# Four score gathers and one load moved across a stage boundary of a graph network kernel

## The chip, the cores and the metric

The kernel runs on one core of a Trainium2 chip. The metric is the device time of one execution in microseconds (us), as the median of several executions. Engines are named as in the profile: PE is TensorE, DVE is VectorE, ACT is ScalarE, POOL is GpSimd, SP is SyncE.

## The reference, cut to what matters

The network has four layers over 512 nodes with 512 channels and 8192 edges (`src`, `dst`). The change lies in the first one, a sparse attention with 8 heads:

```python
z = _ln(x, ln1_g, ln1_b)
q, k, v = (z @ Wq + bq), (z @ Wk + bk), (z @ Wv + bv)      # each reshaped to (L, H, D)
scores = jnp.einsum('ehd,ehd->eh', q[row], k[col]) * scale + bias
m = jax.ops.segment_max(scores, row, num_segments=L)
p = jnp.exp(scores - m[row])
ssum = jax.ops.segment_sum(p, row, num_segments=L)
alpha = p / ssum[row]
out = jax.ops.segment_sum(alpha[:, :, None] * v[col], row, num_segments=L)
```

Here `row` is `src` and `col` is `dst`. Later layers are a graph attention pair, a residual layer and an edge network; they are the same in both kernels.

## The kernel before, in words

Stage A, `attention_scores` (up to L532). PE computes q, k, v and all 512 x 512 x 8 scores. SP stores the scores to `s_dram` in four parts (L286). In the meantime POOL issues 64 indirect DMAs (`row_dram<-rows_in`, L312), which scatter each edge's bias, src and dst to its place in the order of src, in `row_dram`. At the end of the stage the products of edge features with a weight are made for the first 16 of 64 edge tiles, four tiles at a time (k = 0 to 3): PE multiplies, ACT copies PSUM to one half of the two-half buffer `ec` (L455), SP stores that half to `ec_dram` (L292). ACT's copy k waits until the store k - 2 has left its half. Ahead of store k = 2, SP waits for all scatters and loads `row_dram` back as `rows_s` (L290). From it DVE makes `pair_f` (L393), `pair_i` (L396), `dst_s` and `src_local`; `pair_i` is the address of each edge's score in `s_dram`.

Stage B, `attention_edges` (up to L866), works on 70 tiles of 128 sorted edges.
- POOL issues 70 gathers of scores in five groups of 14 (`s<-s_dram,pair_i`, L612), and after them 70 gathers of rows of v (`wA<-v_dram,dst_s`, L617) into a ring of 12 buffers.
- DVE and PE first make one-hot matrices of all tiles, count edges and transpose (L625, L630, L782, L789); ACT copies the transposes (L708) after it has split the first edge features, which SP loads at the stage's start (L592, ACT L704). ACT then copies the counts (L712).
- Then a loop over the five groups (`for g ...` on DVE, ACT and PE): DVE waits for the gathers of group g, adds the bias (L637) and makes arguments (L645); ACT takes the exponentials (L738); PE sums them (L832). Between the groups the same engines make the edge-feature products of the 48 other edge tiles (PE L143, L818, L822; ACT L725, L731; SP store L598). ACT's program has the last product copies (L731) ahead of the exponential of group 4.
- From the sums comes a bound for each node (L663 to L683), it is brought back to the edges (PE L850, DVE L688, L690), ACT takes p (L765), and the value loop begins: DVE multiplies gathered v rows by p (L697), PE sums them by node (L861, L862). POOL's gather t of v waits until DVE has used gather t - 12.

Of the kernel before, what the change touches and what calls it, by code (L numbers as in the profile page):

```python
# [12 lines left out]
F32 = mybir.dt.float32  # L13
# [4 lines left out]
ALU = mybir.AluOpType  # L18
ACT = mybir.ActivationFunctionType
AX = mybir.AxisListType  # L20
Offset = bass.IndirectOffsetOnAxis

P = 128
# [3 lines left out]
NT = N // P  # L27
CT = C // P
ET = E // P
ST = ET + 2 * NT - 2  # L30
PAIRS = ST // 2
ROW = 10
EARLY = 16
H0, D0 = 8, 64
HID = 1024
HT = HID // P
# [172 lines left out]
def attention_scores(cx, st):  # L209
# [3 lines left out]
    tmp = ExitStack()  # L213
    Q, R, Z = 4, 4, 8
    with ExitStack() as first:
# [9 lines left out]
    eaT = cx.sb("eaT0", [P, 2, Q * P], F32R, tmp)  # L225
    ea = cx.sb("ea0", [P, EARLY, EA], F32, tmp)
    Wcf = cx.sb("Wcf", [P, C], F32, tmp)
# [20 lines left out]
    s_vmm, s_qk, s_smm = (cx.sem("s0_" + n) for n in ("vmm", "qk", "smm"))  # L248
    s_wc, s_wch, s_wcl, s_ea, s_ohf, s_hi, s_lo, s_used, s_eatr, s_eaT, s_ecmm, s_ecout = (
        cx.sem("s0_" + n) for n in ("wc", "wch", "wcl", "ea", "ohf", "hi", "lo", "used", "eatr", "eaT", "ecmm", "ecout"))  # L250
    s_rows, s_pairf, s_node = (cx.sem("s0_" + n) for n in ("rows", "pairf", "node"))
    s_qk_out = [cx.sem("s0_qk_out_act"), cx.sem("s0_qk_out_dve")]
    s_ev = [cx.sem("s0_ev_act"), cx.sem("s0_ev_dve")]
    s_st = st["s_st"]
# [6 lines left out]
    s_dram = st["s_dram"].rearrange("(n p c) h -> p n c h", n=NT, p=P)  # L261
# [3 lines left out]
    @block.sync  # L265
    def _(sp):
        sp.dma_start(cx.src_i[:], io["src"].rearrange("(p t) -> p t", p=P)).then_inc(s_src, 16)
        sp.dma_start(cx.dst_i[:], io["dst"].rearrange("(p t) -> p t", p=P)).then_inc(s_in, 16)
        sp.dma_start(bias[:], io["edge_attr_8"].rearrange("(p t) h -> p t h", p=P)).then_inc(st["s_bias"], 16)
        sp.wait_ge(s_blank_set, 3)  # L270
        sp.dma_start(st["row_dram"].rearrange("(p t) f -> p t f", p=P), blank[:]).then_inc(st["s_blank"], 16)
        for i, name in enumerate(("L0_gnn_ln1_g", "L0_gnn_ln1_b", "L0_gnn_bq", "L0_gnn_bk")):
            sp.dma_start(cols[:, i, :], col(io[name], CT), allow_slow_non_contiguous=True).then_inc(s_small, 16)
        sp.dma_start(bv[:], row_b(io["L0_gnn_bv"])).then_inc(s_small, 16)
        sp.wait_ge(s_v, NT)
        sp.dma_start(v_dram, v[:]).then_inc(st["s_vout"], 16)
        sp.wait_ge(split.s_done, 3 * CT)
        sp.wait_ge(st["s_vout"], 16)
        sp.wait_ge(st["s_blank"], 16)
        for k in range(2):  # L280
            sp.dma_start(Wcf[k * EA:(k + 1) * EA, :], io["L3_gnn_W1"][2 * C:2 * C + EA, :]).then_inc(s_wc, 16)
        sp.dma_start(ea[:], io["edge_attr_64"].rearrange("(p t) f -> p t f", p=P)[:, 0:EARLY]).then_inc(s_ea, 16)
        for n in range(NT):
            sp.wait_ge(s_ev[0], (n + 1) * H0 // 2)
            sp.wait_ge(s_ev[1], (n + 1) * H0 // 2)
            sp.dma_start(s_dram[:, n], stage[:, n % 2]).then_inc(s_st[n % 2], 16)  # L286
        for k in range(EARLY // Q):
            if k == EARLY // Q - 2:
                sp.wait_ge(st["s_scatter"], 16 * ET)
                sp.dma_start(st["rows_s"][:], st["row_dram"].rearrange("(p t) f -> p t f", p=P)).then_inc(s_rows, 16)  # L290
            sp.wait_ge(s_ecout, 2 * (k + 1))
            sp.dma_start(ec_dram[:, Q * k:Q * (k + 1)], ec[:, k % 2]).then_inc(st["s_ec"][k % 2], 16)  # L292

    @block.gpsimd
    def _(pool):
        order_pool(pool, order)
        pool.memset(blank[:, :, 0:H0], -1e30).then_inc(s_blank_set, 1)
        pool.memset(blank[:, :, H0:H0 + 1], -1.0).then_inc(s_blank_set, 1)
        pool.memset(blank[:, :, H0 + 1:ROW], 0.0).then_inc(s_blank_set, 1)
        pool.iota(iota_i[:], pattern=[[1, N]], base=0, channel_multiplier=0).then_inc(s_iota, 1)  # L300
        order_places(pool, order)
        pool.memset(hsel[:], 0.0).then_inc(s_hsel, 1)
        pool.memset(cx.ident[:], 0.0).then_inc(s_ident, 1)
        pool.memset(cx.half_pi[:], HALF_PI)
        pool.wait_ge(s_ident, 1)
        pool.affine_select(out=cx.ident[:], in_=cx.ident[:], compare_op=ALU.not_equal, fill=1.0, base=0,
                           pattern=[[-1, P]], channel_multiplier=1).then_inc(s_ident, 1)
        pool.wait_ge(s_col, 3)
        pool.wait_ge(order.sem["row"], 1)
        pool.wait_ge(st["s_blank"], 16)  # L310
        for t in range(ET):
            pool.indirect_dma_start(st["row_dram"], Offset(ap=row_i[:, t:t + 1], axis=0), rows_in[:, t, :], None  # L312
                                    ).then_inc(st["s_scatter"], 16)

    @block.vector
    def _(dve):
# [39 lines left out]
        for u in range(1, NT * H0, 2):  # L356
            n, h = u // H0, u % H0
# [35 lines left out]
        dve.scalar_tensor_tensor(out=st["pair_f"][:], in0=src, scalar=float(N), in1=dst, op0=ALU.mult, op1=ALU.add  # L393
                                 ).then_inc(s_pairf, 1)
        dve.wait_ge(s_pairf, 1)
        dve.tensor_scalar(st["pair_i"][:], st["pair_f"][:], 0.0, None, ALU.max)  # L396
        dve.tensor_copy(st["dst_s"][:], dst)
        dve.tensor_tensor(st["src_local"][:], src, st["tile_node"][:], ALU.subtract)

# [136 lines left out]
def attention_edges(cx, st):  # L536
# [6 lines left out]
    tmp = ExitStack()  # L543
    R, V, M, Q, Z = 4, 12, GUARD_M, 4, 8
    GROUPS = [range(lo, lo + 14) for lo in range(0, ST, 14)]
    SUMS = [range(0), range(0), range(EARLY, 40), range(40, 60), range(60, ET)]
    bound_tiles = [range(lo, min(lo + 32, ST)) for lo in range(0, ST, 32)]
    rows_s, pair_i, dst_s, src_local = (st[n] for n in ("rows_s", "pair_i", "dst_s", "src_local"))
    s = cx.sb("s", [P, ST, H0], F32, tmp)
    diff = cx.sb("diff", [P, ST, H0], F32, tmp)  # L550
    p = cx.sb("p", [P, ST, H0], F32, tmp)
    top = st["top"]
# [26 lines left out]
             "lo", "used_e", "tr", "eaT", "ecmm", "ecout", "eamm", "mean", "s", "diff", "arg", "w", "summed", "sum",  # L579
             "total", "expo", "cand", "best", "bound", "bhi", "blo", "back", "d2", "d3", "p", "lf", "pv", "used")  # L580
    sem = {n: cx.sem("s1_" + n) for n in names}
    s_sg = [cx.sem(f"s1_sg{i}") for i in range(len(GROUPS))]
    s_vg = [cx.sem(f"s1_vg{i}") for i in range(V)]
    ps = cx.ps
    sum_psum = ps[:, 7, 0:NT * M * H0].rearrange("p (n c) -> p n c", n=NT)
# [19 lines left out]

    @block.gpsimd
    def _(pool):
        for i in st["s_st"]:
            pool.wait_ge(i, 16 * NT // 2)
        for g, tiles in enumerate(GROUPS):  # L610
            for t in tiles:
                pool.indirect_dma_start(s[:, t, :], None, st["s_dram"], Offset(ap=pair_i[:, t:t + 1], axis=0)  # L612
                                        ).then_inc(s_sg[g], 16)
        for t in range(ST):
            if t >= V:
                pool.wait_ge(sem["pv"], t - V + 1)
            pool.indirect_dma_start(vg[:, t % V, :], None, st["v_dram"], Offset(ap=dst_s[:, t:t + 1], axis=0)  # L617
                                    ).then_inc(s_vg[t % V], 16)
# [1328 lines left out]
def build_program(nc, io):  # L1947
    with ExitStack() as stack:
        cx = Ctx(nc, io, stack)
# [13 lines left out]
        st = {}  # L1963
# [9 lines left out]
        with ExitStack() as graph:  # L1973
            cx.cnt = cx.sb("cnt", [P, NT, N], F32, graph)
            cx.pen = cx.sb("pen", [P, NT, N], F32, graph)
            cx.rcount = cx.sb("rcount", [P, N], F32, graph)
            cx.ea_mean = cx.sb("ea_mean", [P, N], F32, graph)
            with ExitStack() as layer0:
                st["rows_in"] = cx.sb("rows_in", [P, ET, ROW], F32, layer0)
                st["row_i"] = cx.sb("row_i", [P, ET], I32, layer0)  # L1980
                st["words"] = cx.sb("words", [P, 4], I32, layer0)
                st["top"] = cx.sb("top", [P, H0], F32, layer0)
                st["tile_node"] = cx.sb("tile_node", [P, ST], F32, layer0)
                st["rows_s"] = cx.sb("rows_s", [P, ST, ROW], F32, layer0)
                for name, dt in (("pair_f", F32), ("pair_i", I32), ("dst_s", I32), ("src_local", FP16)):
                    st[name] = cx.sb(name, [P, ST], dt, layer0)
                for name in ("Wch", "Wcl"):
                    st[name] = cx.sb(name, [P, C], F32R, layer0)
                with ExitStack() as products:
                    st["parts0"] = cx.sb("parts0", [P, 8 * C], F32R, products)  # L1990
                st["ec"] = cx.sb("ec0", [P, 2, 4, C], F32, layer0)
                attention_scores(cx, st)
                attention_edges(cx, st)
            attention_out(cx, st)
            with ExitStack() as layer1:
                h1 = cx.sb("h1", [P, NT * H1 * W_], F32, layer1)
                h2 = cx.sb("h2", [P, NT * H1 * W_], F32, layer1)
                gat(cx, st, "g1", gat1_weights(cx), CT, cx.xT, h1, h2, io["L1_gnn_a_src1"], io["L1_gnn_a_dst1"],
                    io["L1_gnn_b1"], st["s_w2"], 16, cx.x)
                gat(cx, st, "g2", cx.wB[:].rearrange("p (k n) -> p k n", k=HT), HT, gat_output(h1), h2, h1,  # L2000
                    io["L1_gnn_a_src2"], io["L1_gnn_a_dst2"], io["L1_gnn_b2"], st["s_w3"], 16, None)
                gat_out(cx, st, gat_output(h2))
            residual_layer(cx, st)
# [27 lines left out]
```

## Time and profile before

| | |
|---|---|
| median of 3 runs | 1152.72 us (1151.48 to 1152.76) |
| the profiled execution | 1152.03 us, span 1150.0 us |
| PE / DVE / ACT / POOL busy | 969.2 / 757.2 / 628.7 / 434.8 us |
| mean granted TensorE clock | 0.923 |

The span is the time from the first to the last instruction of the profile; about 2 us of the execution lie around it. Times in the rows are in us from the start of the span. Stage A takes it up to about 105, stage B up to about 304. The page's chain of work that ended last covers only the end of the program, so what sets the end of stages A and B has to be read from the waits and the order of time at their ends.

### The profile page before, as it was taken

To read this page: it belongs to the slowest core of one execution; us is meant where nothing else is said; L and a number is where in the kernel's file an instruction comes from. 1 tells how busy PE (TensorE), PEld (TensorE's weight loads), DVE (VectorE), ACT (ScalarE), POOL (GpSimd) and SP (SyncE) were. 2 spreads that over 40 slices of the span, in tenths; PEclk is the share of its full clock that TensorE was granted. 3 is DMA by queue.
4 is the path that set the end of the run, shared out by engine and by line. 5 is a ranking of instruction groups with operands and counts; after the bars stand their busy time and mean duration, and the time that the engine had idled before them with its cause. 6 is when DMAs were issued, how large, how long until landed. Compare 5 with 4: busy or idle time off the path is not lost. (4 is left out here: it accounts for less than half of the span.)

```text
span 1150.0 us, 12961 instructions
## 1 busy us (share of the span) xinstructions
PE 969.2 (84%) x4365; PEld 748.7 (65%) x4365; DVE 757.2 (66%) x1473; ACT 628.7 (55%) x820; POOL 434.8 (38%) x360
## 2 busy tenths in 40 slices
PE   2978878799779788897987898779999999999963
PEld 2745366555467577686865776567877887877742
DVE  6575964565466578458855555557787788787756
ACT  2473376111135246544732443589889888888651
POOL 5775777777200000000000000775665676662020
PEclk8988988799899898999898898889999999999986
DMA  6168145966500240100032205798877877883001
GB/s 218 41 251 321 45 168 208 335 194 191 153 4 1 81 176 1 38 1 1 1 115 63 79 1 195 138 173 219 164 141 142 162 152 135 157 158 56 1 27 37
DMA packets 60848, 136.29 MB, mean 119 GB/s; under 512 B 17280, under 2 KB 17280, under 8 KB 58112
## 3 DMA queue, kind: packets, MB, share of 16 engines
q0 software_dynamic: 28320, 52.54, 24.7%
q1 hardware_dynamic: 29840, 77.89, 19.1%
q10 hardware_dynamic: 2640, 5.24, 1.3%
q8 instruction: 27, 0.44, 0.2%
q14 instruction: 21, 0.17, 0.0%
HBM read 105.60 MB, written 30.05 MB: 118 GB/s over the span
## 5 line engine op out<-in xcount | busy, mean ns | idle before, releaser
L1672 POOL DMA_INDIRECT wB<-xa_dram,src_i x64 | 110.1, 1721 | 510.5 <-DMA xa_dram<-xab 425.0
L193 PE MATMUL ps<-parts 128*128 128x512 f32 x792 | 192.8, 404 | 29.3 <-DVE parts L180 27.9
L193 PEld LDWEIGHTS ps<-parts 128*128 128x128 f32 x792 | 153.6, 196 | 68.7 <-issue 19.6
L1834 PE MATMUL ps<-oh,m_hl 128*128 128x512 f32 x512 | 124.7, 396 | 1.1 <-DVE m_hl L1747 1.1
L1681 POOL DMA_INDIRECT wB<-xb_dram,dst_i x64 | 105.7, 1652 | 23.4 <-issue 19.2
L1834 PEld LDWEIGHTS ps<-oh,m_hl 128*128 128x128 f32 x512 | 93.9, 188 | 20.5 <-DVE m_hl L1747 2.0
L143 PE MATMUL ps<-W2h,hh 128*128 128x512 f32 x256 | 101.5, 397 | 3.3 <-DVE hl L1736 3.3
L143 PE MATMUL ps<-W2l,hh 128*128 128x512 f32 x256 | 101.1, 395 | 0.0
L143 PE MATMUL ps<-W2h,hl 128*128 128x512 f32 x256 | 100.9, 394 | 0.0
L861 PE MATMUL ps<-xT,local_f 128*128 128x512 f32 x140 | 79.3, 658 | 5.7 <-DVE xT L697 5.3
L612 POOL DMA_INDIRECT s<-s_dram,pair_i x70 | 70.6, 1008 | 30.8 <-issue 21.0
L617 POOL DMA_INDIRECT wA<-v_dram,dst_s x70 | 73.1, 1044 | 23.1 <-issue 16.1
L312 POOL DMA_INDIRECT row_dram<-rows_in,row_i x64 | 66.4, 1038 | 27.3 <-issue 19.2
L697 DVE TENSOR_TENSOR xT<-wA,p 128x512 f32<-128x512 f32 x70 | 48.2, 694 | 36.8 <-PE ps L862 18.4
L1736 DVE TENSOR_TENSOR hl<-ps,hh 128x512 fp32r<-128x512 f32 x64 | 44.3, 691 | 28.8 <-ACT hh L1776 27.6
L143 PEld LDWEIGHTS ps<-W2h,hh 128*128 128x128 f32 x256 | 49.0, 191 | 14.4 <-DVE hl L1736 3.0
L1713 DVE TENSOR_TENSOR wB<-ps,b_b 128x512 f32<-128x512 f32 x64 | 43.8, 684 | 21.7 <-PE ps L143 21.7
L1721 DVE TENSOR_TENSOR wA<-wB,q 128x1024 f32<-128x1024 f32 x32 | 39.4, 1232 | 24.8 <-ACT q L1790 24.7
L143 PEld LDWEIGHTS ps<-W2h,hl 128*128 128x128 f32 x256 | 48.9, 191 | 10.4
L143 PEld LDWEIGHTS ps<-W2l,hh 128*128 128x128 f32 x256 | 49.0, 191 | 10.2
L1771 ACT ACT_TABLE_LOAD x32 | 41.1, 1283 | 26.1 <-DVE wB L1713 25.7
L1822 PE MATMUL ps<-ident,wA 128*128 128x128 f32 x256 | 34.6, 279 | 19.7 <-DVE wA L1721 19.7
(352 smaller groups left out, 2067.3 us busy)
## 6 DMA issues: line engine op xcount, KB each, us to landing
ec_dram<-ec SPq DMA_DIRECT2D x16, 1024.0 KB, 4.3
wB<-ec_dram SPq DMA_DIRECT2D x32, 512.0 KB, 6.3
s_dram<-wB SPq DMA_DIRECT2D x4, 2048.0 KB, 7.4
wB<-in_L_gnn_W_dram SPq DMA_DIRECT2D x4, 2048.0 KB, 12.2
wA<-in_L_gnn_W_dram SPq DMA_DIRECT2D x2, 2048.0 KB, 10.2
wB<-in_L_gnn_W_dram SPq DMA_DIRECT2D x1, 4096.0 KB, 15.2
wA<-in_L_gnn_W_dram SPq DMA_DIRECT2D x3, 1024.0 KB, 11.8
wA<-in_L_gnn_Wfc_dram SPq DMA_DIRECT2D x1, 2048.0 KB, 19.9
```

The source lines that it names most:

```text
L143: m = pe.matmul(out, lhsT, rhs, start=(k == 0), stop=(k == len(pairs) - 1))
L193: m = pe.matmul(self.ps[:, bank + n, :], a[:, i % 2, 0, cols], b[:, i % 2, 1, :], start=first and j == 0, stop=last and j == 2)
L312: pool.indirect_dma_start(st["row_dram"], Offset(ap=row_i[:, t:t + 1], axis=0), rows_in[:, t, :], None).then_inc(st["s_scatter"], 16)
L612: pool.indirect_dma_start(s[:, t, :], None, st["s_dram"], Offset(ap=pair_i[:, t:t + 1], axis=0)).then_inc(s_sg[g], 16)
L617: pool.indirect_dma_start(vg[:, t % V, :], None, st["v_dram"], Offset(ap=dst_s[:, t:t + 1], axis=0)).then_inc(s_vg[t % V], 16)
L697: dve.tensor_tensor(pv[:, t % R, :].rearrange("p (h d) -> p h d", h=H0), vg[:, t % V, :].rearrange("p (h d) -> p h d", h=H0), p[:, t, :].u ...
L861: pe.matmul(out, one_hot, pv[:, t % R, :], start=False, stop=False)
L1672: pool.indirect_dma_start(g[:, k % G, u, :], None, st["xa_dram"], Offset(ap=cx.src_i[:, B * k + u:B * k + u + 1], axis=0), compute_op=ALU. ...
L1681: pool.indirect_dma_start(g[:, b % G, u, :], None, st["xb_dram"], Offset(ap=cx.dst_i[:, B * b + u:B * b + u + 1], axis=0), compute_op=ALU. ...
L1713: dve.tensor_tensor(x2[:, 1 - r, u, :], ps[:, 2 + u, :], b2[:], ALU.add).then_inc(sem["x2"], 1)
L1736: dve.tensor_tensor(hl[:, r, u].rearrange("p c e -> p (c e)"), ps[:, u, :], hh[:, r, u].rearrange("p c e -> p (c e)").bitcast(F32), ALU.su ...
L1834: m = pe.matmul(ps[:, 4 + c, :], a[:, 1 - r, u, c * P:(c + 1) * P], oh[:, 1 - r, u, :], start=False, stop=False)
```

## The change

SP loads `rows_s` ahead of store k = 1 of the products and not ahead of store k = 2. POOL, at the end of its program of stage A, waits for the score stores and for `pair_i`, and issues the first four of the 70 gathers of scores there. Stage B has the other 66, and no wait ahead of them. The tile `s` is allocated for both stages.

```diff
+AHEAD = 4
...
         for k in range(EARLY // Q):
-            if k == EARLY // Q - 2:
+            if k == 1:
                 sp.wait_ge(st["s_scatter"], 16 * ET)
                 sp.dma_start(st["rows_s"][:], st["row_dram"].rearrange("(p t) f -> p t f", p=P)).then_inc(s_rows, 16)
             sp.wait_ge(s_ecout, 2 * (k + 1))
...
         for t in range(ET):
             pool.indirect_dma_start(st["row_dram"], Offset(ap=row_i[:, t:t + 1], axis=0), rows_in[:, t, :], None
                                     ).then_inc(st["s_scatter"], 16)
+        for i in st["s_st"]:
+            pool.wait_ge(i, 16 * NT // 2)
+        pool.wait_ge(s_pairi, 1)
+        for t in range(AHEAD):
+            pool.indirect_dma_start(st["s"][:, t, :], None, st["s_dram"], Offset(ap=st["pair_i"][:, t:t + 1], axis=0)
+                                    ).then_inc(st["s_sg"], 16)
...
-        dve.tensor_scalar(st["pair_i"][:], st["pair_f"][:], 0.0, None, ALU.max)
+        dve.tensor_scalar(st["pair_i"][:], st["pair_f"][:], 0.0, None, ALU.max).then_inc(s_pairi, 1)
...
-    s_sg = [cx.sem(f"s1_sg{i}") for i in range(len(GROUPS))]
+    s_sg = [st["s_sg"]] + [cx.sem(f"s1_sg{i}") for i in range(1, len(GROUPS))]
...
-        for i in st["s_st"]:
-            pool.wait_ge(i, 16 * NT // 2)
         for g, tiles in enumerate(GROUPS):
-            for t in tiles:
+            for t in tiles[AHEAD:] if g == 0 else tiles:
                 pool.indirect_dma_start(s[:, t, :], None, st["s_dram"], Offset(ap=pair_i[:, t:t + 1], axis=0)
                                         ).then_inc(s_sg[g], 16)
```

## Rows read from the trace of the kernel before

**Rows 1.** The waits, 99 to 300: engine line, waited for, us in total, times, longest.

```profile
DVE s L637 <- DMA s<-s_dram,pair_i: 15.1, 3, 12.6
```

**Rows 2.** Order of time at group 4: start, us, engine line op out<-in, count, [idle before <-releaser].

```profile
200.34 2.11 ACT L731 ACTIVATE ec<-ps 128x1024 f32<-128x1024 f32 x2 [0.20 <-PE ps L143]
...
200.98 0.28 DVE L637 TENSOR_TENSOR s<-s,rows_s 128x112 f32<-128x112 f32 x1 [12.59 <-DMA s<-s_dram,pair_i]
...
202.99 0.95 ACT L738 ACTIVATE xT<-pen 128x896 bf16<-128x896 f32 x1 [0.54 <-DVE pen L645]
```

**Rows 3.** The end of stage A in order of time.

```profile
95.45 3.54 SPq L292 DMA_DIRECT2D ec_dram<-ec  x2
...
96.11 1.28 POOL L312 DMA_INDIRECT row_dram<-rows_in,row_i  x1 [0.30 <-issue]
...
99.80 0.32 SPq L290 DMA_DIRECT2D rows_s<-row_dram  x1
...
102.82 1.94 ACT L455 ACTIVATE ec<-ps 128x1024 f32<-128x1024 f32 x2 [0.91 <-DMA ec_dram<-ec]
...
103.64 0.28 DVE L393 SCALAR_TENSOR_TENSOR pair_f<-rows_s 128x70 f32<-128x70 f32 x1 [6.37 <-DMA rows_s<-row_dram]
103.95 0.20 DVE L396 TENSOR_SCALAR pair_i<-pair_f 128x70 int32<-128x70 f32 x1
...
106.48 0.82 DVE L625 TENSOR_TENSOR local<-iota_h,src_local 128x640 bf16<-128x640 f16 x1 [1.94 <-PEq L69]
```

**Rows 4.** The closing of stage A by engine: ns min/median/max, first and last start.

```profile
L532 POOLq DRAIN  x1: 21847/21847/21847, 80.8 to 80.8; - x1
...
L532 SPq DRAIN  x1: 123/123/123, 105.2 to 105.2; - x1
```

**Rows 5.** DMA issues: out<-in, queue, count, KB each, median us to landing.

```profile
ec_dram<-ec SPq DMA_DIRECT2D x16, 1024.0 KB, 4.3
...
wB<-in_edge_attr_dram SPq DMA_DIRECT2D x1, 1536.0 KB, 7.2
s<-s_dram,pair_i POOLq DMA_INDIRECT x70, 2.3
...
rows_s<-row_dram SPq DMA_DIRECT2D x1, 350.0 KB, 3.8
```

**Rows 6.** Order of time where the value loop begins, on DVE and POOL.

```profile
214.90 2.49 DVE L697 TENSOR_TENSOR xT<-wA,p 128x512 f32<-128x512 f32 x4
...
215.86 1.15 POOL L617 DMA_INDIRECT wA<-v_dram,dst_s  x1 [2.04 <-DVE xT L697]
```

**Rows 7.** The line of the score gathers: ns min/median/max, first and last start.

```profile
L612 POOL DMA_INDIRECT s<-s_dram,pair_i x70: 940/947/1484, 107.2 to 197.8; - x70
```

**Rows 8.** Order of time on POOL: the fifth gather of scores.

```profile
112.64 0.95 POOL L612 DMA_INDIRECT s<-s_dram,pair_i  x1 [0.30 <-issue]
```

**Rows 9.** POOL's drains at three later closings (L866, L1030, L1842).

```profile
L866 POOLq DRAIN  x1: 22366/22366/22366, 281.8 to 281.8; - x1
...
L1030 POOLq DRAIN  x1: 34/34/34, 305.2 to 305.2; - x1
...
L1842 POOLq DRAIN  x1: 9269/9269/9269, 1040.7 to 1040.7; - x1
```

**Rows 10.** Order of time on POOL: the last gather ahead of L866's and L1842's drain.

```profile
294.03 0.95 POOL L617 DMA_INDIRECT wA<-v_dram,dst_s  x1 [0.30 <-issue]
...
1043.15 1.54 POOL L1681 DMA_INDIRECT wB<-xb_dram,dst_i  x1 [0.30 <-issue]
```

**Rows 11.** Order of time as stage B's work begins, on ACT and DVE.

```profile
113.77 0.63 ACT L704 ACTIVATE ea_hl<-wB 128x512 fp32r<-128x512 f32 x1 [9.01 <-DMA wB<-in_edge_attr_dram]
...
115.75 0.96 DVE L630 TENSOR_SCALAR xT<-iota_h,rows_s 128x512 bf16<-128x512 f16 x3 [1.22 <-PE ps L789]
```

**Rows 12.** Order of time where the group loop begins, on DVE and ACT.

```profile
144.95 0.27 DVE L637 TENSOR_TENSOR s<-s,rows_s 128x112 f32<-128x112 f32 x1 [2.03 <-DMA s<-s_dram,pair_i]
...
145.20 1.28 ACT L738 ACT_TABLE_LOAD   x1
```

More of the change, by code:

```diff
@@ L250, in attention_scores @@
         cx.sem("s0_" + n) for n in ("wc", "wch", "wcl", "ea", "ohf", "hi", "lo", "used", "eatr", "eaT", "ecmm", "ecout"))
-    s_rows, s_pairf, s_node = (cx.sem("s0_" + n) for n in ("rows", "pairf", "node"))
+    s_rows, s_pairf, s_pairi = (cx.sem("s0_" + n) for n in ("rows", "pairf", "pairi"))
     s_qk_out = [cx.sem("s0_qk_out_act"), cx.sem("s0_qk_out_dve")]
@@ L548, in attention_edges @@
     rows_s, pair_i, dst_s, src_local = (st[n] for n in ("rows_s", "pair_i", "dst_s", "src_local"))
-    s = cx.sb("s", [P, ST, H0], F32, tmp)
+    s = st["s"]
     diff = cx.sb("diff", [P, ST, H0], F32, tmp)
@@ L1984, in build_program @@
                 st["rows_s"] = cx.sb("rows_s", [P, ST, ROW], F32, layer0)
+                st["s"] = cx.sb("s", [P, ST, H0], F32, layer0)
                 for name, dt in (("pair_f", F32), ("pair_i", I32), ("dst_s", I32), ("src_local", FP16)):
```

## The prediction

> **What bounds the kernel now.** I read four views. The waits of stage B come first: DVE stands 12.6 us at one place for the gathers of scores [rows 1]. That looks as if POOL's gathers set the end of the group loop, so that starting them earlier pays one for one. The second view, the order of time at group 4, qualifies it: DVE gets its last group at 200.98, but ACT's last product copies end only at 200.34 + 2.11 = 202.45, and the exponential that stands behind them starts at 202.99 [rows 2]. ACT had 0.54 us to spare. Two chains end together there: POOL's gathers, and the chain from the opening of stage B over the one-hot loop and the count copies to the products, on DVE, PE and ACT. The second hangs on the moment the stage opens. The third view is the end of stage A in order of time [rows 3], the fourth the closing of its block by engine [rows 4]: the stage opens once the last engine has drained. That was SP, at 105.2 + 0.12 = 105.32; the first work follows at 106.48, 1.16 later [rows 3, 4]. POOL's drain ended at 80.8 + 21.85 = 102.65, although its last scatter ended at 96.11 + 1.28 = 97.39: there is a tail of 5.26 us, hidden so far.
>
> **The change, part by part.** *The load of rows ahead of store 1.* It stood behind store 1 on SP, issued at 95.45 + 3.54 - 0.32 = 98.67, and went out at 99.80, 0.8 us after SP was free, when the scatters had landed [rows 3]. The scatters are unchanged, so it goes out at 99.80 again: no gain in issue. It landed 3.8 us later, behind the megabyte of store 1. Without that store ahead of it, it lands sooner. Bounds: 3.8, and 2.3, the landing of a gather of scores, which carries almost no bytes [rows 5]. A store of 1024 KB takes 4.3 [rows 5], so 350 KB should take 2.3 + 0.34 x (4.3 - 2.3) = 3.0. I take that: landed at 102.8. The Trainium skill, page "DMA: Bandwidth & Descriptors", section "Anatomy of one DMA", fits 2.0 us plus the bytes over 436 GB/s for GpSimd's path, an estimate of 2.8 us, where the row here shows 3.8 behind a store. By the page the sum would be 0.2 us smaller, by the row 0.8 larger.
>
> *Store 1 behind the load.* It goes out at 99.80 + 0.32 = 100.12, 1.45 later. ACT's last copies already wait for its landing (0.91 us, start 102.82 [rows 3]); they start near 104.3 and end near 106.2, so SP issues store 3 and is drained at 106.8 and not 105.3. These 1.5 us cost nothing only because POOL comes later still (next); with that cover gone they are the price.
>
> *POOL's four gathers in stage A.* The score stores went out ahead of the first product store (95.45 [rows 3]), so POOL's wait for them is met. DVE needs 103.95 + 0.20 - 103.64 = 0.51 us from the rows to `pair_i` [rows 3]: 103.3. POOL follows some 0.3 us later, as its gather at 215.86 followed DVE's first product, which ended about 215.6 [rows 6]: 103.6. Four gathers of 0.95 with 0.30 between them [rows 7, 8] are 3 x 1.25 + 0.95 = 4.7 us: 108.3. Only the closing of the block is queued behind them on POOL, and all five engines wait for that.
>
> *The drain.* Three POOL drains follow indirect DMAs. The tails after the end of the last one: 5.26 us in stage A; 281.8 + 22.37 - 294.98 = 9.2 in stage B; 1040.7 + 9.27 - 1044.69 = 5.3 in the edge network [rows 9, 10]. With no indirect DMA in the stage a POOL drain takes 0.034 us (L1030 [rows 9]). No row shows a drain after four gathers only: bounds 0 and 9.2; I take 5.3, two of the three. POOL is drained at 113.6, with nothing beside it to cover the tail. Stage B opens 113.6 - 105.3 = 8.3 us later for every engine.
>
> *What stage B gives back.* First, the 0.54 us that ACT waited at group 4 [rows 2], plus 0.1 by which ACT instructions overlap: 0.65. Second, DVE stood 1.22 us for PE at 115.75, and PE for ACT, which had waited until 113.77 for edge features [rows 11]. Their load of 1536 KB took 7.2 us [rows 5]; it was issued at 113.77 - 7.2 = 106.5, on top of store 3, which can't have been issued before ACT's copies ended at 104.76. After the change store 3 is out of the way. I take 1.2 back, bounds 0 and 1.2. DVE's wait of 2.03 us for group 1 gives nothing: ACT's table load, behind the count copies, starts at 145.20, when DVE already has that group [rows 12], so this chain doesn't hang on gathers. The group loop ends 8.3 - 0.65 - 1.2 = 6.4 us later. Meanwhile POOL's fifth gather starts at 113.6 + (107.2 - 105.3) = 115.5; it was at 112.64 [rows 8]. Even the gathers come 2.9 us later, not 5.4 (112.64 - 107.2) earlier.
>
> *The value loop* takes the shift whole. POOL's ring of 12 was full and POOL stood 2.04 us until DVE's first product at 214.90 [rows 6]; now it waits longer, and the loop runs at the same pace from a start 6.4 us later. All later stages shift with it.
>
> Sum on the profiled execution: 1152.03 + 6.4 = 1158.4. The median lies 0.7 above that execution: **1159.1 us**, 0.55% slower.
>
> **The rivals.** Within 0.2% (2.3 us), about what a measurement of this kernel can tell, is no change.
>
> 1. *A long tail.* The drain takes 9.2 us as at the end of stage B: 3.9 more, 1163.0. For it: it is one of three values. Against it: it follows a row of 70 gathers of v, and the four here bring almost no bytes.
> 2. *A short tail.* It grows with the number of DMAs behind it, and after four is about half, 2.6 us: 1156.4. For it: the bounds lie at 0 and 9.2. Against it: 64 scatters and a thinner row of gathers in the edge network gave the same 5.3.
> 3. *The other side: no tail.* Four small gathers leave nothing to drain (0.034 us [rows 9]). POOL arrives at 108.3, stage B opens 3.0 later, less 0.65 and 1.2, is + 1.15: 1153.9, which is no change. It decides if POOL is drained before 109.5 (105.3 plus the bound of 2.3 plus the give-back of 1.85). POOL's 5.4 us are then spent by the three engines that waited for it.
> 4. *Faster.* POOL's gathers alone bind, and the opening of stage B doesn't matter: without a tail the fifth gather is at 108.3 + 1.9 = 110.2, 2.4 us early, 1150.3. It needs ACT slack that [rows 2] don't have. The Trainium skill, "DMA: Bandwidth & Descriptors", "Rules for kernel authors", says to issue a DMA early, compute, and wait late; by that rule this rival would hold. The trace agrees that the gathers are waited for, but the closing of the block is a wait that comes at once.
> 5. *The load doesn't do what the words say.* It isn't earlier in any case (99.80). If it lands after 3.8 us as before, all is 0.8 later, 1159.9: inside the forecast's own range.
>
> **How the numbers follow.** Forecast (tail about 5.3): 0.58, its own range 1157.0 to 1161.3, from the landing (- 0.7, + 0.8), long gathers among the four (up to 1.48 for 0.95 each [rows 7]) and a give-back between 0.65 and 1.85. Rival 1: 0.11; rival 2: 0.14; rival 3: 0.12; rival 4: 0.05. The range leaves out rival 4, rival 3 below its middle and the upper part of rival 1: 1154.0 to 1163.0. Faster 0.05, same 0.12, slower 0.83.
>
> **What would show it.** In the profile after: the load of rows at 99.8, store 1 near 100.1, POOL's first gather of stage A near 103.6 and the fourth's end near 108.3; a POOL drain at the closing of stage A that ends near 113.6, all others before it; DVE's first work of stage B near 114.8 and POOL's first gather there near 115.5; DVE's wait at group 4 shrunk from 12.6 to about 8.4, and ACT's exponential of group 4 near 209.4, behind its own copies and not behind DVE; the first product of the value loop near 221.3. I am wrong if POOL is drained before 109.5, or if that exponential starts before 205.

## The result, and the profile after

| | before | after |
|---|---|---|
| median | 1152.72 us (7 runs, 1144.28 to 1155.34) | 1159.26 us (7 runs, 1157.97 to 1160.70) |
| the profiled execution | 1152.03 us, span 1150.0 | 1159.64 us, span 1157.6 |
| mean granted TensorE clock | 0.923 | 0.924 |

The ratio is 1.0070, its 95% interval 1.0047 to 1.0092: slower by 0.7%. The forecast was 1159.1 us. Where the time went is read in the same order as before the change. Lines of the changed kernel are 1 to 7 higher than those of the kernel before.

The end of stage A in order of time, after; it answers to [rows 3]:

```profile
94.98 0.32 SPq L293 DMA_DIRECT2D ec_dram<-ec  x1
...
95.83 1.23 POOL L313 DMA_INDIRECT row_dram<-rows_in,row_i  x1 [0.30 <-issue]
...
99.35 0.32 SPq L291 DMA_DIRECT2D rows_s<-row_dram  x1
...
99.71 7.75 SPq L293 DMA_DIRECT2D ec_dram<-ec  x3
...
102.72 0.28 DVE L400 SCALAR_TENSOR_TENSOR pair_f<-rows_s 128x70 f32<-128x70 f32 x1 [5.78 <-DMA rows_s<-row_dram]
103.03 0.20 DVE L403 TENSOR_SCALAR pair_i<-pair_f 128x70 int32<-128x70 f32 x1
104.06 0.98 POOL L319 DMA_INDIRECT s<-s_dram,pair_i  x1 [7.00 <-DVE pair_i L403]
105.18 1.94 ACT L462 ACTIVATE ec<-ps 128x1024 f32<-128x1024 f32 x2 [3.72 <-DMA ec_dram<-ec]
...
107.84 0.94 POOL L319 DMA_INDIRECT s<-s_dram,pair_i  x1 [0.30 <-issue]
...
115.62 0.82 DVE L630 TENSOR_TENSOR local<-iota_h,src_local 128x640 bf16<-128x640 f16 x1 [12.01 <-PEq L70]
```

The closing of stage A by engine, after, with ns min/median/max and the start; it answers to [rows 4]:

```profile
L539 POOLq DRAIN  x1: 9207/9207/9207, 105.2 to 105.2; - x1
L539 SPq DRAIN  x1: 123/123/123, 107.5 to 107.5; - x1
```

POOL is drained last, at 105.2 + 9.2 = 114.4. Its fourth gather ended at 107.84 + 0.94 = 108.78, so the tail (the time from the end of POOL's last gather to the end of its drain) is 5.6 us, with nothing beside it. SP, last before, was done at 107.6. Stage B opens at 115.62; it was 106.48 [rows 3]: 9.14 us later.

As stage B's work begins, after; it answers to [rows 11]:

```profile
122.46 0.63 ACT L709 ACTIVATE ea_hl<-wB 128x512 fp32r<-128x512 f32 x1 [15.34 <-DMA wB<-in_edge_attr_dram]
...
124.70 0.35 DVE L635 TENSOR_SCALAR xT<-iota_h,rows_s 128x512 bf16<-128x512 f16 x1 [1.90 <-PE ps L794]
```

DVE's wait for PE, 1.22 us before, which the forecast had given back, is still there, and is 1.90. Group 4 of the score gathers, after, answers to [rows 2]:

```profile
202.66 0.94 POOL L617 DMA_INDIRECT s<-s_dram,pair_i  x1 [0.30 <-issue]
...
209.19 0.28 DVE L642 TENSOR_TENSOR s<-s,rows_s 128x112 f32<-128x112 f32 x1 [9.75 <-DMA s<-s_dram,pair_i]
209.36 1.94 ACT L736 ACTIVATE ec<-ps 128x1024 f32<-128x1024 f32 x2 [0.49 <-PE ps L144]
...
211.24 0.95 ACT L743 ACTIVATE xT<-pen 128x896 bf16<-128x896 f32 x1
```

ACT's exponential of group 4 stands right behind its own copies, with no wait, and starts at 211.24, where it was at 202.99 [rows 2]: 8.25 later. The value loop, after, answers to [rows 6]:

```profile
223.43 2.49 DVE L702 TENSOR_TENSOR xT<-wA,p 128x512 f32<-128x512 f32 x4
...
224.38 1.15 POOL L622 DMA_INDIRECT wA<-v_dram,dst_s  x1 [5.77 <-DVE xT L702]
```

The first product is 8.5 later, and POOL, its ring full, now stands 5.77 us and not 2.04. The closing of stage B by engine, after, answers to [rows 9]:

```profile
L871 POOLq DRAIN  x1: 22877/22877/22877, 289.9 to 289.9; - x1
...
L871 PEldq DRAIN  x1: 2482/2482/2482, 307.7 to 307.7; - x1
```

Stage B ends with POOL's drain at 312.8, before at 304.2: 8.6 later. The end of the span is 7.6 later. What changes in between is the length of the two stages behind stage B. They are, before (stretch and its length in us, busy times of PE, PE's weight loads, DVE, ACT and POOL, then granted clock, DMA share and GB/s):

```profile
304.20:393.40 89.20, 73.38 (x323) 58.47 (x323) 55.11 (x103) 36.72 (x62) 0.00 (x0) 0.94 0.10 30
393.40:483.00 89.60, 74.33 (x357) 63.85 (x357) 60.41 (x185) 47.70 (x83) 0.00 (x0) 0.89 0.23 83
```

and after:

```profile
312.80:404.40 91.60, 75.91 (x323) 60.63 (x323) 55.09 (x103) 36.73 (x62) 0.00 (x0) 0.93 0.11 29
404.40:490.40 86.00, 70.78 (x357) 60.62 (x357) 60.33 (x185) 47.81 (x83) 0.00 (x0) 0.94 0.23 86
```

The same instructions take 2.4 us more in the first, at nearly the same granted clock, and 3.6 less in the second, at 0.94 for 0.89 of it. No instruction of these two stages was changed, so I don't count these terms to the change. They are why one pair of spans can't be read to better than a few us, and why the experiments below are compared stage by stage beside their medians.

### The profile page after: what moved, and what is told of

The parts are those of the page before. It is cut to its first block and busy times, and to the rows that moved or that the text cites. A ratio compares the mean times of both kernels' runs of the same rounds, so it can differ in the third digit from the quotient of the medians.

```text
span 1157.6 us, 12961 instructions
## 1 busy us (share of the span) xinstructions
PE 968.1 (84%) x4365; PEld 747.8 (65%) x4365; DVE 757.8 (65%) x1473; ACT 628.5 (54%) x820; POOL 439.7 (38%) x360
## 5 line engine op out<-in xcount | busy, mean ns | idle before, releaser
L1677 POOL DMA_INDIRECT wB<-xa_dram,src_i x64 | 114.7, 1792 | 505.4 <-DMA xa_dram<-xab 423.8
L866 PE MATMUL ps<-xT,local_f 128*128 128x512 f32 x140 | 78.9, 655 | 5.3 <-DVE xT L702 4.4
L617 POOL DMA_INDIRECT s<-s_dram,pair_i x66 | 67.6, 1024 | 27.2 <-issue 19.8
```

The costliest lines, as they stand in the source:

```text
L866: pe.matmul(out, one_hot, pv[:, t % R, :], start=False, stop=False)
L1677: pool.indirect_dma_start(g[:, k % G, u, :], None, st["xa_dram"], Offset(ap=cx.src_i[:, B * k + u:B * k + u + 1], axis=0), compute_op=ALU. ...
```

## The experiments

Each kernel was timed beside the kernel before on the same chip; the ratio is against that.

### Which part costs: the load or the gathers

`rows_only` has the load ahead of store 1 and nothing else; `gathers_only` has the four gathers and leaves the load where it was.

```diff
-            if k == EARLY // Q - 2:
+            if k == 1:
```

> The kernel before with the load of rows ahead of store 1 and nothing else; POOL issues no gather in stage A. Theory (the tail of POOL's drain behind the four gathers is the cost): the tail stays hidden, stage B opens when SP is drained, about 107.5 and not 105.3 because store 1 is late, so 1.5 to 2.2 us slower than before, ratio 1.001 to 1.002. Rival (the order of load and store is the cost, the gathers are harmless): about 7 us slower, ratio 1.006.

> The changed kernel with the load of rows back in its old place ahead of store 2; the four gathers stay in stage A. Theory: POOL is drained 5 to 6 us after the fourth gather, at 115 to 116, and the kernel is 7 to 8 us slower than before, ratio 1.006 to 1.007. Rival (the order of load and store is the cost): no slower than before, ratio 1.000.

`rows_only`: 1152.22 us (10 runs), ratio 1.0019 (0.9993 to 1.0045). Its end of stage A:

```profile
102.65 0.28 DVE L393 SCALAR_TENSOR_TENSOR pair_f<-rows_s 128x70 f32<-128x70 f32 x1 [6.01 <-DMA rows_s<-row_dram]
...
105.05 1.94 ACT L455 ACTIVATE ec<-ps 128x1024 f32<-128x1024 f32 x2 [3.95 <-DMA ec_dram<-ec]
...
108.72 0.83 DVE L625 TENSOR_TENSOR local<-iota_h,src_local 128x640 bf16<-128x640 f16 x1 [5.17 <-PEq L69]
```

The rows land a microsecond earlier and nothing uses it; the copies wait 3.95 us for store 1, and SP, drained at 107.5, opens stage B 2.2 later than before. The exponential of group 4 is 1.8 late, at 204.83. On the whole kernel that can't be told from no change; the rival's 1.006 lies outside the interval.

`gathers_only`: 1158.93 us (6 runs), ratio 1.0075 (1.0050 to 1.0100), the whole loss of the change. SP was drained at 105.0, POOL at 115.0:

```profile
L539 SPq DRAIN  x1: 123/123/123, 104.9 to 104.9; - x1
L539 POOLq DRAIN  x1: 9207/9207/9207, 105.8 to 105.8; - x1
```

So the gathers cost, and the load is hidden behind them, as forecast.

### What the tail depends on: the number of gathers

`ahead1` and `ahead14` are the changed kernel with another count.

```diff
-AHEAD = 4
+AHEAD = 1
```

> The changed kernel with one gather ahead and not four. Theory with a tail of fixed length: POOL ends 3.8 us earlier, its drain about 110.7, so stage B opens 3.8 us earlier than in the changed kernel and the whole is 3.5 to 4 us slower than before, ratio 1.003. Rival (the tail grows with the number of gathers, 1.4 us each): POOL is drained at 106.4, SP sets the opening at 107.5, 1.5 to 2.2 us slower than before, ratio 1.0015.

> The changed kernel with the whole first group of 14 gathers ahead. Theory: ten more gathers of 1.25 us before the barrier, and a tail no longer than with four: stage B opens 9 to 12.5 us later than in the changed kernel, and the kernel takes 16 to 20 us more than before, about 1168 to 1172. Rival (the cost is one drain, whatever is ahead of it): 1159.

`ahead1`: 1155.62 us (10 runs), ratio 1.0048 (1.0029 to 1.0067). One gather, and its drain:

```profile
104.17 0.98 POOL L319 DMA_INDIRECT s<-s_dram,pair_i  x1 [6.95 <-DVE pair_i L403]
111.77 0.82 DVE L630 TENSOR_TENSOR local<-iota_h,src_local 128x640 bf16<-128x640 f16 x1 [8.04 <-PEq L70]
```

```profile
L539 POOLq DRAIN  x1: 6612/6612/6612, 103.9 to 103.9; - x1
```

The tail is 103.9 + 6.6 - (104.17 + 0.98) = 5.4 us after one gather, 5.6 after four. `ahead14` (one execution, 1175.98 us, span 1173.9) had this drain:

```profile
L539 POOLq DRAIN  x1: 18005/18005/18005, 110.8 to 110.8; - x1
```

Its last gather ended at 121.37 + 0.94 = 122.31, so the tail is 6.4 us. A price of 1.4 us for each gather is refuted: 1, 4 and 14 gathers give 5.4, 5.6 and 6.4. A small growth with the number is not, and `ahead14` took longer than the 1168 to 1172 us that were expected: its stage B opens some 14 us later than in the changed kernel, for ten gathers of 1.25, a first gather 1.05 later and a longer tail.

### What the tail is: a wait for landings, and in stage A more than that

`probe` is the kernel before with gathers nobody uses, by this function, in five later stages: 1, 4 and 16, then 4 with a wait for their landing behind them, and 4 with a wait for late work of the stage.

```diff
+def probe(cx, st, block, count, then=None):
+    @block.gpsimd
+    def _(pool):
+        for t in range(count):
+            pool.indirect_dma_start(st["scratch"][:, t, :], None, st["s_dram"], Offset(ap=cx.src_i[:, t:t + 1], axis=0)
+                                    ).then_inc(st["s_probe"], 16)
+        if then is not None:
+            pool.wait_ge(*then)
```

> The kernel before, with gathers whose data nobody uses put at the start of five later stages where POOL has nothing else, so that the closing drain of each shows the tail by itself, under other engines' work: 1 gather (stage after B), 4 (first graph attention), 16 (second), 4 and then a wait until they have landed (its output), 4 and then a wait for PE's first hidden-layer result, much later (residual layer). The drains don't show in the time. Theory with a fixed tail: drain ends 5.3 to 5.7 us after the last gather's end with 1, 4 and 16. Rival: it grows with the number (1.4, 5.6, over 20 us). Of the two with a wait: if the drain waits for landings or works off something in the background, it takes under 0.1 us after the late wait; if its length is its own, it takes about 5 us even then.

One execution, 1151.34 us. The drain after one gather (which ended at 308.22 + 0.94 = 309.16), and those behind the two waits:

```profile
L1042 POOLq DRAIN  x1: 5237/5237/5237, 308.0 to 308.0; - x1
```

```profile
L1509 POOLq DRAIN  x1: 371/371/371, 602.7 to 602.7; - x1
```

```profile
L1597 POOLq DRAIN  x1: 380/380/380, 648.6 to 648.6; - x1
```

The stages with four and with sixteen share a line:

```profile
L1456 POOLq DRAIN  x2: 8549/12306/16063, 399.8 to 493.3; - x2
```

One gather leaves a tail of 4.1 us, four 4.9 (the last ended at 403.48), sixteen 1.9 (507.43). Where POOL had waited for the landing first, the drain took 0.37 us, and wait and drain together 602.7 + 0.37 - (597.14 + 0.94) = 5.0, as the tail alone did in the stage with four. Behind a late wait it takes 0.38. The equal 5.3 to 5.7 that I expected of one, four and sixteen was wrong. In these stages the tail is the time until the DMAs have landed, and not a price of the drain.

At the end of stages A and B landing is only a part of it. In the changed kernel the fourth gather has landed 3.5 us after its start, at 107.84 + 3.5 = 111.3. Its time to landing:

```profile
DMA to landing us min/median/max: 3.5/3.5/3.5
```

and the core's DMA traffic from 111.4 to 114.4:

```profile
DMA packets 0, 0.00 MB, mean 0 GB/s; under 512 B 0, under 2 KB 0, under 8 KB 0
```

POOL's drain ends at 114.4 all the same, 3.1 us after the landing and with no DMA of the core under way. So it was before: SP's load of rows waits for all scatters and went out at 99.80 [rows 3], and the drain ended at 102.65 [rows 4], 2.9 us later. At the end of stage B, before, DVE used the last of the v gathers at 299.12:

```profile
299.12 0.69 DVE L697 TENSOR_TENSOR xT<-wA,p 128x512 f32<-128x512 f32 x1 [1.11 <-DMA wA<-v_dram,dst_s]
```

The drain ended 5.1 us after that, at 304.2. In `ahead14` the last gather has landed at 121.37 + 2.3 = 123.7 and the drain ends at 128.8, again 5.1 later. What POOL's drain waits for in this second part no run shows. The indirect DMAs since the drain before are 64 (2.9 us), 68 (3.1), 78 (5.1) and 140 (5.1), and the probes had at most 16, so it may grow with their number. The edge network speaks against a plain price for each: there it is 1043.15 + 5.6 = 1048.8 to 1050.0 [rows 9, 10], 1.2 us after 128.

`gathers_nodrain` is `gathers_only` with POOL's drain, both parts of it, taken out of the closing of stage A; the landings are still waited for, in stage B, where DVE uses them.

```diff
-    block = tmp.enter_context(nc.Block())
+    block = tmp.enter_context(nc.Block(no_gpsimd_drain=True))
```

> The kernel with the four gathers in stage A and the load in its old place, but the block of stage A is closed without POOL's drain. Theory (the barrier waits for the drain, and the drain for the landings of the gathers): POOL reaches the barrier right after its fourth gather, about 109.5, stage B opens about 110.7 and not 116.2, and the kernel is 3.5 us slower than before instead of 8, ratio 1.003; unless the drains of the second barrier (L69, L70) take the wait over, then it stays at 8. Rival (the gathers slow the kernel in another way than by the drain, as by traffic or by POOL's late start in stage B): it stays 7 to 8 us slower in either case.

1153.01 us (10 runs), ratio 1.0014 (0.9989 to 1.0038). The four gathers end at 109.09 + 0.94 = 110.03, and stage B opens a microsecond later:

```profile
109.09 0.94 POOL L319 DMA_INDIRECT s<-s_dram,pair_i  x1 [0.30 <-issue]
...
111.04 0.82 DVE L630 TENSOR_TENSOR local<-iota_h,src_local 128x640 bf16<-128x640 f16 x1 [6.18 <-PEq L70]
111.63 1.05 POOL L617 DMA_INDIRECT s<-s_dram,pair_i  x1 [1.60 <-POOLq L70]
```

That is 5.2 earlier than in `gathers_only` (116.23), and the median falls by 5.9 (from 1.0075 to 1.0014 of the kernel before, each on its own chip). So the drain is what the gathers cost. What is left is what the forecast's third rival described: POOL's four gathers, spent by all engines, with an opening 4.6 later than before and a time that can't be told from no change. The fourth rival is tested by it too. Without a tail and with the fifth gather at 111.63, a microsecond ahead of [rows 8], the kernel isn't faster, and the exponential of group 4 starts at 207.29, 4.3 later than before.

### What fewer gathers in stage B would be worth

`skip4` is the kernel before without the first four gathers in stage B; one plain load on SP fills their four tiles with other scores, so that it leaves out the right scores of these tiles; `skip4_swap` also puts ACT's exponential of group 4 ahead of its last product copies, and `swap` does that alone.

```diff
...
+        sp.dma_start(s[:, 0:4, :], st["s_dram"].rearrange("(q f) h -> q f h", q=P)[:, 0:4]).then_inc(s_four, 16)
...
-            for t in tiles:
+            for t in tiles[4:] if g == 0 else tiles:
...
```

```diff
-            if g == len(GROUPS) - 1:
-                products_out(ET // Q - 1)
             exponentials(g)
+        products_out(ET // Q - 1)
```

> The kernel before without the first four gathers of scores: these four tiles are filled by one plain load with other scores, so that work is left out and the output isn't the reference's. POOL's row of gathers thus ends 5.4 us earlier and stage B opens as before. Theory (ACT's product copies stand right behind, with 0.54 us to spare): 0.6 us faster, ratio 0.9995, no more than a measurement can tell. Rival (POOL's gathers alone bind the group loop, so that starting them early would have paid): 5.4 us faster, ratio 0.995.

> As the one without the first four gathers (the same work left out), and ACT takes the exponential of group 4 ahead of its last product copies. Theory (the two chains end together, and this removes both): ACT's exponential of group 4 starts near 200.2 and not 202.99, 2.8 us faster than before, ratio 0.9976. Rival (the copies don't bind, the chain ends elsewhere): no faster than without the swap.

> The kernel before, with one change: on ACT the exponential of group 4 stands ahead of the last product copies, and not behind them. Theory of two chains that end together at group 4: ACT's last copies (2.1 us) leave the path, the exponential starts right after DVE's group 4, which was at 200.98 before, so at about 202.3 and not at 202.99, unless the gathers land no earlier. Gain 0.5 to 0.7 us, ratio 0.9994 to 0.9996, which can't be told from no change. Rival: the opening of stage B alone sets the group loop; then the exponential starts 2 us earlier, near 201, ratio 0.998.

`skip4`: 1148.80 us (12 runs), ratio 0.9979 (0.9962 to 0.9996). `skip4_swap`: 1147.92 (12), 0.9967 (0.9950 to 0.9985). `swap`: 1149.66 (12), 0.9994 (0.9973 to 1.0015). So four gathers less, for next to nothing, are worth about 0.2%, 0.3% with the exchange; the change could hardly have earned more, and the 0.5% of `skip4`'s rival lies outside its interval. The exchange alone can't be told from no change: its exponential moved to 201.50, but the first product came at 213.63 and is, from a stage B opened at 105.21, as far from the opening as in the kernel before (108.42 us in both). The gain of `skip4` isn't to be seen at that point of its profiled execution either (216.47), so where its 0.2% arises stays open.

Group 4 in `skip4`:

```profile
194.54 0.94 POOL L614 DMA_INDIRECT s<-s_dram,pair_i  x1 [0.30 <-issue]
...
201.12 0.28 DVE L641 TENSOR_TENSOR s<-s,rows_s 128x112 f32<-128x112 f32 x1 [11.05 <-DMA s<-s_dram,pair_i]
```

POOL's last score gather starts 3.3 us earlier than in the kernel before (197.85), and DVE gets its group no earlier (201.12; 200.98 in [rows 2]). I had expected the whole of the lead to arrive. When it arrives goes with SP's product store just ahead of the gather (start of the store, start of the gather, DVE's start):

| kernel | last store ahead of it | last score gather | DVE has group 4 | gather to DVE |
|---|---|---|---|---|
| before | 191.44 | 197.85 | 200.98 | 3.1 |
| `swap` | 191.00 | 196.37 | 199.52 | 3.2 |
| `skip4_swap` | 191.63 | 193.68 | 200.50 | 6.8 |
| `skip4` | 193.46 | 194.54 | 201.12 | 6.6 |
| after | 201.09 | 202.66 | 209.19 | 6.5 |
| `gathers_only` | 201.90 | 203.44 | 208.77 | 5.3 |

A gather that starts over 5 us after a store of 1024 KB is used 3.1 us later, one within 2.1 us of it after 5.3 to 6.8. Six more kernels fit: `rows_only`, `swap_nodrain` and `swap_nodrain_b` have 3.1 at 5.2 us and more, `ahead1` 3.7 at 4.9, `gathers_nodrain` and `w1_late` 7.2 at 2.0 and 0.3. This fits gathers that queue behind the store's bytes; no kernel here moves the store alone, so it isn't shown. The Trainium skill, page "DMA: Bandwidth & Descriptors", section "Rules for kernel authors", says that DMAs issued from SP, ACT and GpSimd all run on the same 16 engines and interleave; the table fits that and doesn't prove it.

### The give-back that failed

`w1_late` is the changed kernel with the 2048 KB load of weights, which follows that of the edge features on SP, issued behind the first product store of stage B.

```diff
-        sp.dma_start(cx.wB[:, 0:CT * HID].rearrange("p (k n) -> p k n", k=CT), rows(io["L0_gnn_W1"])
-                     ).then_inc(st["s_w1"], 16)
         for k in range(EARLY // Q, ET // Q):
             sp.wait_ge(sem["ecout"], 2 * (k - EARLY // Q + 1))
             sp.dma_start(ec_dram[:, Q * k:Q * (k + 1)], ec[:, k % 2]).then_inc(st["s_ec"][k % 2], 16)
+            if k == EARLY // Q:
+                sp.dma_start(cx.wB[:, 0:CT * HID].rearrange("p (k n) -> p k n", k=CT), rows(io["L0_gnn_W1"])
+                             ).then_inc(st["s_w1"], 16)
```

> The changed kernel, with the 2048 KB load of the first weights of the edge network issued behind the first product store of stage B, and no longer right behind the load of the edge features. Theory: the forecast's give-back of 1.2 us failed because what the edge features' load competes with is that weight load, which follows it in every version, and not store 3. Then the edge features land in about 5 us and not in 6.8, DVE's wait for PE at 124.70 (1.90 us) shrinks by 1 to 1.9 us, and ACT's exponential of group 4 starts at 209.4 to 210.2 and not at 211.24; time about 1.0 to 1.8 us under the changed kernel, 1.0050 to 1.0065 of the kernel before. Rival: the load takes 6.8 us for its own size, or PE's start is held by something else; then the wait stays near 1.9 us, the exponential starts at 211.2 and the time is that of the changed kernel.

1166.06 us (6 runs), ratio 1.0126 (1.0094 to 1.0158). My theory fell, and the move did harm. The load of edge features, now alone, took as long as before:

```profile
wB<-in_edge_attr_dram SPq DMA_DIRECT2D x1, 1536.0 KB, 6.7
```

```profile
122.66 0.63 ACT L710 ACTIVATE ea_hl<-wB 128x512 fp32r<-128x512 f32 x1 [15.20 <-DMA wB<-in_edge_attr_dram]
...
124.78 0.89 DVE L636 TENSOR_SCALAR xT<-iota_h,rows_s 128x512 bf16<-128x512 f16 x2 [1.64 <-PE ps L795]
```

It takes 7.2 us on top of store 3 [rows 5], 6.8 beside the weights alone and 6.7 with neither; at most 0.5 us was ever to be had. The weights then went out among the product stores, and ACT's copies wait for those. ACT's waits for the stores, 114 to 225 (us in total, times, longest), in the changed kernel:

```profile
ACT ec L736 <- DMA ec_dram<-ec: 4.3, 3, 1.8
```

and in `w1_late`:

```profile
ACT ec L737 <- DMA ec_dram<-ec: 11.3, 3, 6.1
```

They grow by 7.0 us, and ACT's waits for PE at the same copies from 4.4 to 7.2. The first product of the value loop comes at 233.15, 9.7 later than in the changed kernel; the median is 6.8 higher (ratio 1.0126 for 1.0070).

### A version that beats both

`swap_nodrain` is the kernel before with the exchange on ACT and POOL's drain out of the closings of stages A and B; `swap_nodrain_b` has it out of stage B's alone.

> The kernel before with that exchange on ACT and with the wait of POOL's drain for its DMAs taken out of the closing of stage A and of stage B; the rest is as before. Stage A: POOL was drained at 102.65 and SP at 105.3, so nothing changes there. Stage B: POOL was drained at 304.2 and PE at 302.4, so the next stage opens 1.8 us earlier. Together with 0.5 to 0.7 from the exchange 2.3 to 2.5 us, ratio 0.9978 to 0.9980. Rival: the next stage's first work waits for something else that ends at the same time (a load or POOL's landed gathers), and only the exchange is left: 0.9995.

> The kernel before with the exchange on ACT and with the wait of POOL's drain for its DMAs taken out of the closing of stage B alone; stage A's closing is as before. In the kernel with both closings changed the rows load went out 2.7 us later than before, since the scatters had landed later, and stage B opened 2.3 us later. Theory: that was that execution's, and the closing of stage A has no part in the gain; stage B's own length shrinks from 199.3 us (the exchange alone) to 197.0 as there, and the ratio is 0.9971 to 0.9980 again. Rival: the scatters' late landing came with the missing wait in stage A; then this version is the better one, by up to 2.3 us, ratio 0.9955 to 0.9965.

`swap_nodrain`: 1147.41 us (12 runs), ratio 0.9971 (0.9953 to 0.9990). `swap_nodrain_b`: 1148.94 (12), ratio 0.9982 (0.9965 to 1.0000). From the first work of stage B to the first of the next stage, the kernel before takes 198.8 us, `swap` 199.3 and each of the two 197.0. PE is the last to end now, and the next stage opens 1.2 us after its drain. The two, with stage A's closing different, don't separate by their intervals, so I take the gain to be stage B's. Nor do their medians separate from that of `swap`: the 2.3 us are read in the stage's length alone; in both the profiled execution opened stage B late, at 108.0, and why isn't settled. Against the change asked about, `swap_nodrain` is 1.0% faster, a comparison through the kernel before.

## Why the prediction was right, and where a step was wrong

The mechanism held in the main: the gathers cost what the closing waits for, and the load is hidden. The median was met within 0.2 us, but that closeness is luck. The sum behind it was 2.2 us short at the end of stage B: 0.84 in the opening, 0.96 in the give-back (0.89 for 1.85), and 0.35 that came on top between ACT's exponential of group 4 and the stage's end. What closed the gap had nothing to do with the forecast.

- *The load of rows.* Forecast to go out at 99.8 and to land 3.0 us later. It went out at 99.35 (stage A ran 0.45 ahead) and DVE began 3.4 later. The Trainium skill, page "DMA: Bandwidth & Descriptors", section "Anatomy of one DMA", has a fit for GpSimd's path that gives an estimate of 2.8 us. The row behind a store has 3.8, and the measured value lies between.
- *Store 1 and ACT's copies.* Forecast: copies near 104.3, SP drained at 106.8 behind POOL. Measured 105.18 and 107.6: the wait was 3.7 us and not some 2.4. It lies behind POOL's drain, as said, and `rows_only` shows what it costs uncovered: 2.2 us of opening, where I had 1.5.
- *POOL's gathers.* 4.7 us for four, exactly. But POOL started 0.8 us after `pair_i`, and not 0.3. The instruction in the row that gave the 0.3 had waited 2.04 us; this one had waited 7.0. What makes the difference wasn't tested.
- *The tail.* Taken at 5.3 from two of three rows, measured 5.6. That the two rows agreed was chance: the one of stage A has 2.4 us to the landing and 2.9 behind it, the one of the edge network 4.1 and 1.2, and the new one 2.5 and 3.1. `ahead1`, `ahead14` and `probe` reject the half tail of rival 2 and the 9.2 of rival 1; `gathers_nodrain` shows what rival 3 would have been, and that rival 4 doesn't hold even so. Rival 5 was that the load lands after 3.8 us; it landed after 3.3.
- *The opening.* Forecast 8.3 later, measured 9.1. From the issue of the load it is 16.3 us to DVE's first work and was to be 15.0: 0.4 of landing, 0.5 of POOL's start, 0.3 of tail, 0.1 of the rest.
- *The give-back: the step that failed.* "After the change store 3 is out of the way. I take 1.2 back, bounds 0 and 1.2." The lower bound was nearer: nothing had come back by the count copies. The load lands 0.4 us sooner after its issue, and DVE's wait for PE grew from 1.22 to 1.90. From the opening to ACT's first count copy it took 36.64 us before and 36.98 after. In the second 8.5 us from the opening the granted clock is 0.80 where it was 1.00, so PE's transposes behind that landing ran slower. PE had come to its wait for ACT sooner and stood 2.16 us there, where it was 1.43 before; before, the clock stayed at 1.00 behind that wait and a transpose took 0.22 us; after, it fell to the lower level (1.2 GHz), and for some 3 us one took 0.31. Later, between the count copies and the end of ACT's last product copies, the changed kernel was 0.63 shorter, which no run explains. I had asked only what else was in the queue, and not what the load takes alone.
- *ACT's slack at group 4.* 0.65 was right: the wait is gone, worth 0.60. The exponential is 8.25 late where the opening is 9.14; the 0.89 between are these 0.60, the 0.63 and the lost 0.34. But DVE's last group arrived only 0.1 us ahead of ACT's readiness: `pen`, the arguments of the exponentials, ended near 211.1. The gathers were no longer late by issue, and late by landing. DVE's wait shrank to 9.75 and not to 8.4.
- *The value loop and behind.* The shift came through whole, 8.5 at the first product and 8.6 at the end of stage B. At the end of the span it is 7.6, with the two unchanged stages shown above between.

At the end of stage B the sum should have been 8.6 and not 6.4. That the median moved by 6.5 is the changed length of later stages (- 1.0 in the profiled pair) and the spread of the medians (before's profiled execution lay 0.7 below its median, after's 0.4 above).

The second 8.5 us from the opening, before and after, in the form of the stretches above:

```profile
114.90:123.40 8.50, 7.25 (x41) 3.00 (x41) 7.65 (x22) 2.90 (x6) 6.43 (x7) 1.00 0.43 148
```

```profile
124.00:132.50 8.50, 7.73 (x37) 3.39 (x38) 7.44 (x21) 2.45 (x5) 6.67 (x7) 0.80 0.40 133
```

## What to carry to other kernels

A DMA issued ahead of a closing that drains its queue isn't early: the closing waits for its landing, here for 3 to 5 us more, and all engines wait for the closing, so count what ends last there before an issue is moved across it. A long wait for gathers on one engine says nothing of a gain while another chain arrives within a microsecond behind it. Before a transfer is credited with going faster once a neighbour is gone, find out what it takes alone.

## What the runs showed of the hardware

- POOL's drain after indirect DMAs waits at least for their landing: tails of 5.4, 5.6 and 6.4 us after 1, 4 and 14 gathers at the end of stage A, 4.1, 4.9 and 1.9 after 1, 4 and 16 in quieter stages, and a drain of 0.37 where POOL had waited for the landing of four. Why sixteen leave less than one stays open.
- At the end of stages A and B it goes on 2.9 to 5.1 us after the last landing, in the changed kernel with no DMA packet of the core under way. That is over half of each tail read so, the 9.2 us behind the v gathers too. What it waits for there stays open.
- The same gather of 128 short rows is used 3.1 us after its start or up to 7.2, depending, it seems, on a store of 1024 KB issued within about 2 us ahead of it.
- A 1536 KB load took 6.7 us alone, 6.8 with 2048 KB behind it in its queue, 7.2 on top of a store: what is issued behind it hardly touches it.
